# Regrouping the fields of a two-layer interaction network, with the field-pair sums moved to TensorE

### Which function is being tuned?

```python
e = jnp.stack([tbl_f[ids[:, f]] for f in range(26)], axis=1)     # (512, 26, 32)
def layer(x_prev, x0, W, b):
    return jnp.einsum('bik,bjk,hij->bhk', x_prev, x0, W) + b[None, :, None]
x1 = layer(e, e, W1, b1)                                         # W1 (128, 26, 26)
x2 = layer(x1, e, W2, b2)                                        # W2 (128, 128, 26)
z = jnp.sum(jnp.concatenate([x1, x2], axis=1), axis=-1)          # (512, 256)
h = jnp.concatenate([z, dense_ctx], axis=1)                      # (512, 272)
h = jnp.maximum(h @ W_top1 + b_top1, 0.0)                        # 512 wide
h = jnp.maximum(h @ W_top2 + b_top2, 0.0)                        # 256 wide
y = h @ W_top3
```

### What does the change do?

The 26 fields are regrouped into groups of 8, 8 and 10 (before: 7, 6, 1 and 12). List one holds the pairs within the groups; list two holds the 64 pairs of the first two groups and, as 16 further columns, those fields themselves. With the last ten fields and a column of ones as the moving side, one product of list two gives both the triple sums and the pair sums that VectorE made before. VectorE writes the products, the squares and the diagonal, each product over at most 512 elements in a partition; ScalarE only empties PSUM. SyncE rearranges the sums of list two between partitions by 13 small transfers a tile. The gathers have a buffer for each tile. The second product buffer shares its memory with the weight matrix.

```diff
-CLIQUES = [(0, 7), (7, 6), (13, 1), (14, 12)]
+N_OF = (8, 8, 10)
...
+UV = 128
+RAW = UV + NU * NV
+NP = RAW + NUV
...
-        emb = sb("emb", [P, 2, F * K])
+        emb = sb("emb", [P, NQ, F * K])
...
-        prod = sb("prod", [P, SQ, NP])
-        diag = sb("diag", [P, SQ, F + 1, NG])
+        prod_0 = sb("prod_0", [P, SQ * NP])
+        v_or_prod_1 = sb("v_or_prod_1", [P, F * NCOL])
+        vmat = v_or_prod_1[:]
+        prods = (prod_0[:], v_or_prod_1[:, 0:SQ * NP])
+        diag = sb("diag", [P, 2, SQ, F + 1, NG])
...
         def _(sp):
...
+            for q in range(NQ):
+                sp.wait_ge(sum2_out, (q + 1) * T2)
+                if q:
+                    sp.wait_ge(z1_filled, q)
+                for h in range(2):
+                    sp.dma_start(sums2[h * NU * NV:(h + 1) * NU * NV],
+                                 sums2_raw[0:NU * NV, h * HALF2:(h + 1) * HALF2]).then_inc(halves_moved, 16)
+                sp.dma_start(gram[0:NU * NV, 0], sums2_raw[0:NU * NV, NA2]).then_inc(gram_moved, 16)
+                for a in range(NA2):
+                    r = NU * NV + a * NUV if a < GRAM0 else (a - GRAM0) * NUV
+                    sp.dma_start(gram[r:r + NUV, int(a >= GRAM0)], sums2_raw[NU * NV:ROWS2, a]).then_inc(gram_moved, 16)
...
             for q in range(NQ):
-                if q >= 2:
-                    pool.wait_ge(emb_turned, NPART * (q - 1))
-                    pool.wait_ge(fields_summed, q - 1)
...
+            def z_of(q):
+                pe.wait_ge(halves_moved, 32 * (q + 1))
+                for i in range(HALF2):
+                    nc.tensor.matmul(z2_bank[:, 0:P], wgt2[:, i, :], sums2[:, i, :], start=(i == 0), stop=False)
+                pe.wait_ge(gram_moved, 16 * GRAM_MOVES * (q + 1))
                 if q:
                     pe.wait_ge(y_ready, q)
+                nc.tensor.matmul(z1_bank[:, 0:P], wgt3[0:ROWS3, 0, :], gram[0:ROWS3, 0, :], start=True, stop=False)
+                nc.tensor.matmul(z1_bank[:, 0:P], wgt3[:, 1, :], gram[:, 1, :], start=False, stop=False)
+                pe.wait_ge(sum1_out, (q + 1) * T1)
+                nc.tensor.matmul(z1_bank[:, 0:P], wgt1[:, F, :], sums1[:, F, :], start=False,
+                                 stop=True).then_inc(z1_filled, 1)
+                for l in range(F):
+                    mm = nc.tensor.matmul(z2_bank[:, 0:P], wgt1[:, l, :], sums1[:, l, :], start=False, stop=(l == F - 1))
+                mm.then_inc(z2_filled, 1)
...
             for q in range(NQ):
-                triple_sums(q, 0)
-                triple_sums(q, 1)
-                triple_sums(q, 2)
...
+                for n in range(T2):
+                    list_two(q, n)
+                    if q and n == 1:
+                        mlp_first(q - 1)
+                for n in range(T1):
+                    list_one(q, n)
+                    if q and n == 1:
+                        mlp_second(q - 1)
+                    if q and n == 4:
+                        mlp_third(q - 1)
+                if q == 0:
                     turn_weights()
...
+                z_of(q)
...
+            def first_groups(q):
+                dve.wait_ge(gathered[q][0], 16 * len(PARTS[0]))
+                turn(q, SLOT[0], field(q, U0, NU), NU)
+                turn(q, SLOT[1], field(q, V0, NV), NV)
...
+                et, pd = emb_t[:, q % 2], prods[q % 2]
+                for t0 in range(0, SQ, 8):
+                    nc.vector.tensor_tensor(at(pd, t0 * NP + UV, (NP, 8), (NV, NU), (1, NV)),
+                                            at(et, t0, (1, 8), (SQ, NU), (0, NV)),
+                                            at(et, SLOT[1] * SQ + t0, (1, 8), (0, NU), (SQ, NV)), ALU.mult)
+                nc.vector.tensor_copy(at(pd, RAW, (NP, SQ), (NU, 2), (1, NU)),
+                                      at(et, 0, (1, SQ), (SLOT[1] * SQ, 2), (SQ, NU)))
+                for c in range(2):
+                    for t0 in range(0, SQ, 16):
+                        square(q, c, 0, NU // 2, NU, t0, 16)
+                square(q, 0, NU // 2, 1, NU // 2, 0, SQ, parts=2)
+                on_diagonal(q, U0, NU, (SLOT[0], SLOT[1], 2))
+
+            def last_group(q):
+                dve.wait_ge(gathered[q][1], 16 * len(PARTS[1]))
                 dve.wait_ge(fetch_done, 1)
...
+                on_diagonal(q, A0, NA2, (SLOT[2], NA2, 1)).then_inc(two_ready, 1)
+                for t0 in range(0, SQ, 8):
+                    square(q, 2, 0, NA2 // 2, NA2, t0, 8)
+                square(q, 2, NA2 // 2, 1, NA2 // 2, 0, SQ).then_inc(one_ready, 1)
...
-            def cross_products(q):
-
-
-                e = emb[:, q % 2]
-                if q:
-                    dve.wait_ge(gram_ready, q)
-                for i in range(2):
-                    u_of = bass.AP(e.tensor, e.offset + i * UH * K, [list(e.ap[0]), [K, UH], [0, C3], [1, K]])
-                    a_of = bass.AP(e.tensor, e.offset + A0 * K, [list(e.ap[0]), [0, UH], [K, C3], [1, K]])
-                    nc.vector.tensor_tensor(cross[:, i], u_of, a_of, ALU.mult).then_inc(crossed, 1)
...
+            first_groups(0)
+            fetch()
+            last_group(0)
+            fold_v(False)
+            fold_v(True)
+            dve.wait_ge(turned_filled, len(turns))
+            nc.vector.memset(at(prods[1], ONES, (NP, SQ), (1, 1)), 1.0)
+            for q in range(1, NQ):
+                first_groups(q)
+                last_group(q)
```

More of the change, by code:

```diff
@@ L40 @@
 M1, M2 = N1 // P, N2 // P
-CLIQUES = [(0, 7), (7, 6), (13, 1), (14, 12)]
[L44 to L85, removed]
+OF, NF, ROWS, RP = 14, 2, 1000, 8
 NA = ROWS // RP
@@ L88, with pair_pieces @@
 assert NA * RP == ROWS and NA <= P
[L89 to L93, removed]
-G1, G2 = 4, 8
[L97 to L100, removed]
+N_OF = (8, 8, 10)
+U0, V0, A0 = 0, 8, 16
+NU, NV, NA2 = N_OF
+NUV = NU + NV
+FIRST = (0, 18, 8)
+ORDER = [f for c in range(3) for f in range(FIRST[c], FIRST[c] + N_OF[c])]
+assert sorted(ORDER) == list(range(F)) and FIRST[2] <= OF and OF + NF <= FIRST[2] + NA2
+LIST1 = [0, 36, 72]
+ONES = 127
+UV = 128
+RAW = UV + NU * NV
+NP = RAW + NUV
+XCOL = RAW
+NCOL = XCOL + NA2 * NUV
+assert NCOL == F * (F + 1) // 2 + 1 and A0 + NA2 == F
+SLOT = (0, 12, 24)
+NSLOT = 39
+PARTS = [[f for f in range(f0, f1) if not OF <= ORDER[f] < OF + NF] for f0, f1 in ((0, NUV), (NUV, F))]
+NPART = len(PARTS)
+G1, G2 = 4, 8
+T1, T2 = SQ // G1, SQ // G2
+W1, W2 = (F + 1) * NG, (NA2 + 1) * NG
+ROWS2 = NP - UV
+HALF2 = NA2 // 2
+GRAM0 = 2
+NB = NA2 - GRAM0
+ROWS3 = NU * NV + GRAM0 * NUV
+def pair_pieces(n):
+    for d in range(n // 2 + 1):
+        if 2 * d == n:
+            yield d, 0, n // 2, False
+        else:
+            yield d, 0, n - d, False
+            if d:
+                yield d, n - d, d, True
 def build(nc, ids, ids_of, marks, tables, dense_t, w1, w2_t, columns, w_top1, w_top2, y):
@@ L217, in build @@
         block = ctx.enter_context(nc.Block())
[L221 to L238, removed]
+        def at(base, off, *dims):
+            return bass.AP(base.tensor, base.offset + off, [list(base.ap[0]), *map(list, dims)])
@@ new lines, in v_of, with columns_of @@
+        def v_of(l, col, n):
+            return at(vmat, l * NCOL + col, (1, n))
+        both = [two_fields[:, i, :] for i in range(HALF2)]
+        one = [v_of(l, 0, P) for l in range(F)] + [w1_pairs[:, 0:P]]
+        three = [w1_pairs[:, UV:UV + ROWS3], w1_pairs[:, UV + ROWS3:NCOL]]
+        turns = [(sources[i:i + 4], wgt, i)
+                 for sources, wgt in ((both, wgt2), (three, wgt3), (one, wgt1)) for i in range(0, len(sources), 4)]
+        def columns_of(src):
+            n = 1
+            for _, count in src.ap[1:]:
+                n *= count
+            return n
@@ L315, in _ @@
                     pe.wait_ge(v_out, l - 3)
-                nc.tensor.matmul(bank[l % 4][:, SB:NCOL], w2_sb[:, l, :], w1_pairs[:, SB:],
+                nc.tensor.matmul(bank[l % 4][:, 0:NCOL], w2_sb[:, ORDER[l], :], w1_pairs[:],
                                  start=True, stop=True).then_inc(v_filled, 1)
-            pe.wait_ge(mlp_in, 16 * 4)
+            pe.wait_ge(v_out, F)
             pe.wait_ge(masked_ready, 1)
[L321 to L336, removed]
+            def moving(q, t, l0):
+                return diag[:, q % 2, t, l0:].rearrange("p l g -> p (l g)")
@@ L337, in triple_sums, with list_two @@
+            def list_two(q, n):
+                if n == 0:
+                    pe.wait_ge(two_ready, q + 1)
+                n2 = q * T2 + n
                 if n2 >= 2:
                     pe.wait_ge(sum2_out, n2 - 1)
[L339 to L345, removed]
-                    for t in range(t0, t0 + G1):
-                        o = t % G1 * NS1
-                        mm = nc.tensor.matmul(sum1_banks[n1 % 3][:, o:o + NS1], prod[:, t, 0:P], columns_of(t),
-                                              start=True, stop=True)
-                    mm.then_inc(sum1_filled, 1)
-                    for t in range(t0, t0 + G1):
```

(184 more changed lines are left out.)

454 lines of the change are left out of this document (112 added, 342 removed).

### Where does the old version spend its time?

How to read it: one execution, slowest core, us unless ns; L and a number is a source line. 1 busy time by engine, 2 the same in 40 slices (tenths; PEclk the granted TensorE clock), 3 DMA queues, 4 the chain that set the end, 5 groups by cost and what they waited for, 6 DMA issues and landing times.

```text
span 193.0 us, 2879 instructions
## 1 busy us (share of the span) xinstructions
PE 148.4 (77%) x1088; PEld 127.9 (66%) x1088; DVE 132.6 (69%) x268; ACT 106.1 (55%) x230; POOL 122.1 (63%) x102
## 2 busy tenths in 40 slices
PE   0099997829999990089999921999995069999994
PEld 0066673228989890078999920989995058899993
DVE  0780999999999290899626818997194689927510
ACT  2027797397357790853375709565483594471141
POOL 4777888788899788778877977788778600000000
PEclk9999999555699998555999995799999658999999
DMA  4987200000000000010001010100100000000000
GB/s 114 303 216 179 67 12 7 14 15 14 7 7 3 15 10 12 14 17 11 3 14 17 3 14 10 17 10 7 17 13 9 12 2 3 0 0 3 0 0 0
DMA packets 5590, 5.75 MB, mean 30 GB/s; under 512 B 2481, under 2 KB 4779, under 8 KB 5577
## 3 DMA queue, kind: packets, MB, share of 16 engines
q1 hardware_dynamic: 2504, 4.00, 7.2%
q0 software_dynamic: 3072, 1.58, 5.7%
HBM read 5.57 MB, written 0.00 MB: 29 GB/s over the span
## 4 chain that ended last, share of the span: by engine, by line
POOL 27%; PE 25%; DVE 24%; DMA 10%; issue 8%; ACT 2%; SPq 2%; POOLq 1%; DVEq 0%
POOL emb L291 27%; PE bank L348 10%; DMA table_sb<-in_tbl 8%; DVE vmat L693 7%; PE bank L353 5%; DVE prod L773 4%; PE bank L378 3%; DVE cross L837 3%; DMA emb<-in_tbl,idx 2%; DVE fetched L802 2%; ACT diag L500 2%; DVE prod L784 1%; DVE masked L796 1%; PE bank L454 1%; DVE emb_t L822 1%
## 5 line engine op out<-in xcount | busy, mean ns | idle before, releaser
L291 POOL DMA_INDIRECT emb<-in_tbl,idx x96 | 121.4, 1265 | 30.7 <-issue 28.3
L348 PE MATMUL bank<-diag,prod 128*128 128x108 f32 x256 | 43.6, 324 | 14.7 <-DVE prod L773 10.1
L500 ACT ACTIVATE diag<-emb_t 32x48 f32<-32x48 f32 (+2 forms) x64 | 37.6, 588 | 24.1 <-DVE emb_t L822 23.6
L348 PEld LDWEIGHTS bank<-diag,prod 128*128 128x128 f32 x256 | 38.5, 230 | 18.0 <-DVE prod L773 10.3
L530 ACT ACTIVATE sums<-bank 128x432 f32<-128x432 f32 x32 | 17.0, 532 | 25.9 <-PE bank L348 25.9
L773 DVE TENSOR_TENSOR prod<-emb_t 128x160 f32<-128x160 f32 (+8 forms) x80 | 28.1, 422 | 0.4
L316 PE MATMUL bank<-w_pairs,sums 128*128 128x352 f32 x52 | 18.2, 510 | 10.7 <-DMA sums<-in_w_t 9.7
L378 PE MATMUL bank<-sums,wgt 128*128 128x128 f32 x208 | 23.9, 275 | 0.0
L378 PEld LDWEIGHTS bank<-sums,wgt 128*128 128x128 f32 x208 | 23.5, 192 | 0.0
L837 DVE TENSOR_TENSOR cross<-emb 128x2688 f32<-128x2688 f32 x8 | 23.3, 2953 | 0.1
L850 DVE TENSOR_REDUCE gram<-cross 128x84 f32<-128x2688 f32 x8 | 23.2, 2943 | 0.0
(11 more groups left out here) (84 smaller groups left out, 152.8 us busy)
## 6 DMA issues: line engine op xcount, KB each, us to landing
sums<-in_w_t SPq DMA_DIRECT2D x2, 832.0 KB, 8.2
emb<-in_tbl,idx POOLq DMA_INDIRECT x96, 2.4
wt<-in_W_top SPq DMA_DIRECT2D x2, 512.0 KB, 8.8
ids_row<-in_ids_of SPq DMA_DIRECT2D x1, 500.0 KB
w_sb<-in_w SPq DMA_DIRECT2D x1, 338.0 KB, 2.9
table_sb<-in_tbl SPq DMA_DIRECT2D x2, 125.0 KB
idx<-in_ids SPq DMA_DIRECT2D x1, 52.0 KB, 2.2
wt_d<-in_W_top SPq DMA_DIRECT2D x1, 32.0 KB, 6.6
```

The costliest lines, as they stand in the source:

```text
L291: nc.gpsimd.indirect_dma_start(out=emb[:, q % 2, f * K:(f + 1) * K], out_offset=None, in_=tables[f], in_offset=bass.IndirectOffsetOnAxis(a ...
L348: mm = nc.tensor.matmul(sum1_banks[n1 % 3][:, o:o + NS1], prod[:, t, 0:P], columns_of(t), start=True, stop=True)
L500: nc.scalar.activation(diag[rows, ts, f0:f0 + n, g], emb_t[rows, q % 2, f0:f0 + n, ts].rearrange("p f t -> p t f"), ACT.Copy)
```

### What were the times without the change?

| | before |
|---|---|
| time, median of 3 runs | 194.2 us |
| span of the profiled execution | 193.0 us |
| TensorE busy (matmul) | 148.4 us |
| VectorE busy | 132.6 us |
| ScalarE busy | 106.1 us |
| GpSimd busy | 122.1 us |

### Did it help?

Change in run time: +8.7%.

The changed kernel takes 211.19 us (210.19 to 212.05, 4 runs) against 194.08 us before: 1.087 times the time, 95% interval 1.080 to 1.094. It is slower by 17.1 us. Of the four experiments, the last two have runs that differ among themselves by 8 to 9%, so only stretches of their profiled execution are used, and the profile of the kernel with pauses is that of its longest execution, 189.0 us.

The account below looks back on a forecast made before the run. Gathers until near 130 us plus an end of about 43 us gave 173 us; the wait for folded weights, then TensorE's three tiles, gave 177 us. The later was taken: 177 us, between 168 and 188 us.

Parts of the forecast that it names:

- What sets the pace: Whole kernel: GpSimd's 96 gathers space the four tiles, busy 121.4 us and nearly back to back until 152.6 us.
- What frees the gathers: GpSimd beside VectorE: without long products, gathers fall to about 1.0 us and the last starts near 130 us.
- VectorE's work: VectorE in each tile, with diagonal and squares taken from ScalarE: some 19 us, below the gathers' pace.
- The end behind the last gather: After the last gather starts: transposes, lists, second sum, layers, landing and clock take about 43 us, no shorter than before.
- landing and a lower clock: Last term of the end after the last gather: 6 us of the about 43 us.
- The second bound: Tiles 1 to 3: VectorE awaits folded weights until near 72 us; TensorE's three tiles of 27 us end near 177 us.
- The strongest way to a slower end: Gathers: pieces of 512 and new copies hold them up, last stays at 152.6 us, kernel 197 us; chance of slower 0.07.

Follow-up runs that it names:

- the last two: Changed kernel with the previous tile's layers moved ahead of list two: 192.16 to 206.74 us; changed kernel with 44 unused products before the last tile's list two: 195.19 to 212.51 us.

### Why was the prediction wrong?

It forecast 177 us, between 168 and 188 us, and a faster kernel; the kernel takes 211.19 us.

**What sets the pace.** The prediction said that the four tiles wait for GpSimd's gathers. That was right: the chain of waits after lies 61% on the gathers.

**What frees the gathers.** This is the step that failed. The prediction read from the trace before that a long two-input VectorE instruction holds a gather up, and expected that with the cross products gone and the rest cut into pieces of 512 elements a gather would take about 1.0 us, so that the last would start near 130 us. It started at 159.9 us, and the mean gather took 1.343 us. The length of the single product is not what counts: in an unbroken row of products a gather can be held across several of them, and one lasted 8.49 us beside products of about 1 us. **This is the main cause of the outcome: with a pause of about 0.1 us behind each product, and nothing else changed, the last gather started at 139.8 us and the kernel took 187.5 us, 23.7 us less and 4% faster than the kernel before.** Cutting the same products four times finer without pauses made it 228.91 us, with a gather of 11.40 us. The change took the cross products away, but it put the products of the first two groups of each tile into one row of some 9.4 us with a single copy between them. What the gathers took beyond 0.944 us each therefore did not fall; it rose from 30.8 to 38.3 us, and with the pauses it was 18.0 us. Not every gather beside such a row is held for the rest of it: in the last tile two took 1.54 and 1.67 us. What decides which one is held no run shows.

The Trainium skill ("SBUF — State Buffer", section "SBUF: two separate sides") says that VectorE and GpSimd share a pair of memory ports under an exclusive lock held for a whole instruction, and that a DMA issued from GpSimd stalls while VectorE works in one of its two-port modes, which a float32 copy sets off, because GpSimd then cannot write the descriptors. The traces agree that gathers stall beside VectorE, and some holds ended with one product, as in the kernel before, where a gather beside the first of two cross products came in before the second was over. They do not agree that a hold is that of one instruction: here it was 8.49 us across several, and pauses between them let the gathers in. The longest gather stood beside nine products with two inputs and one copy, and the gather beside the copies onto the diagonal took 0.97 us. The lock itself no run here shows.

**VectorE's work.** About 19 us a tile were forecast. For the third tile the transposes, products and copies add up to 20.1 us after the change. That was right, and the end did not wait for this work itself: VectorE has 1% of the chain of waits after.

**The end behind the last gather.** 43 us were forecast, 49.9 us measured. The term that was too small is "landing and a lower clock", 6 us: landing took 2.3 us and the low clock 9.8 us. TensorE ran its last tile's work at 1.2 GHz for 20 us after waiting 11.7 us for the gathers. With 44 further products, whose result is not used, ahead of it and no wait, the same work took 35.2 us instead of 44.9 us, at the full clock. In the kernel before, TensorE had waited 8.6 us, the clock rose about 3 us into the last tile's lists, and from their first product to the end it took 35.1 us. So of the 16.8 us by which the profiled execution grew, 7.3 us are held gathers and 9.8 us are the low clock (less 0.3 us between the last gather and the lists). The low clock came behind the wait for the gathers: with the pauses behind VectorE's products TensorE did not wait before the last tile and needed 35.1 us. Why the clock came back sooner in the kernel before is open.

**The second bound.** The prediction put the start of the second tile on VectorE near 72 us, when the folded weights are turned, and TensorE's three tiles behind it at 27 us each, with the end near 177 us; 72 us and three times 27 us are 153 us, and what the other 24 us are it does not say. VectorE started at 69.6 us. With the pauses this bound came out as the one that counts, and it lies at 187 us. There TensorE began the second tile at 89.3 us, 17 us after VectorE had begun it; its third tile took 26.1 us (from 125.6 to 151.7 us), but the second took 36.4 us, and its first 20 us ran at a granted clock of 0.50. It is the same clock term, left out here too.

**The strongest way to a slower end.** The prediction also said that pieces of 512 elements and the new copies might hold gathers up as the long products did, with 197 us. For the pieces that is what happened, and a slower end had 7 chances in 100. The rows it rested on spoke for it more than that: they showed that two gathers were held, not that shorter pieces let them through.

### What carries over to other kernels?

Where gathers issued by GpSimd set the pace, look at the length of VectorE's unbroken rows of products, not only of the single one: here rows of pieces of about 1 us and about 0.4 us held a gather for 8.49 and 10.63 us, and a wait on VectorE's own signal between pieces, 0.1 us each, took 23.7 us off the kernel. Removing work is not enough if what is left stands in the way as before: VectorE was busy 22.4 us less here, and the gathers took 7.5 us more. And an end that begins after a wait of TensorE is best priced at the low clock until rows of the same work show otherwise.

### What did the runs show that was not expected?

Finer pieces were worse: gathers of 143.4 us in all with products of about 0.4 us, 128.9 us with products of about 1 us, 108.6 us with the products of 1 us and pauses.

A close row of short operations does not hold every gather: in the kernel before, six gathers started in a row of 67 short sums of VectorE, 10.41 us long; five took 0.94 to 1.11 us and one 3.11 us. What makes the difference was not tried, nor whether the signal behind each product would do without the wait.

The granted clock stayed at 0.50 for 20 us while TensorE was busy without a gap (165 to 185 us), with list two and the first layer; before, with lists one and two in turn, it rose within about 3 us. What in the work makes the difference was not tried.
